# Key spreading and expert gating moved from DVE to ACT in an eight-tile decoder kernel, with a new order of steps

### Which function is being tuned?

```python
# a1
k = (kv_latent @ Wk_up.T).reshape(b, t, N_HEADS, HEAD_DIM)
scores = jnp.einsum('bqhd,bkhd->bhqk', q, k) * scale
...
# a2
kh = _split_heads(k @ Wk.T + bk)
scores = jnp.einsum('bhqd,bhkd->bhqk', qh, kh) / jnp.sqrt(jnp.float32(D_K))
scores = jnp.where(mask == 0, jnp.float32(NEG), scores)
...
# f1, 8 experts, 2 of them with a gate that is not zero
comb = jnp.where(topk_mask, w, jnp.zeros_like(w))
y = jnp.einsum('bsd,edf->bsef', x, expert_W) + expert_b
out = jnp.einsum('bsef,bse->bsf', y, comb) / K
```

### What does the change do?

ACT now spreads the keys of a1 and a2, with one instruction for each 128x128 part, where DVE used one instruction of 128x512. A column `a2_bkm` holds the bias of the a2 keys times the mask of each group. ACT also multiplies the expert outputs of f1 by the gates in all tiles, one instruction per expert. POOL sums tiles 0 to 4 as before; for tiles 5 to 7 DVE now sums the gated outputs. The table of costs has new numbers, LEAD goes from 4050 to 2250, a table NUDGE shifts each stage of each tile, and nearly all of DEFER is new, so the order of steps on every engine is another.

```diff
-                  ("a1_k", PE, ["a1_xTc"], "M a1_k"), ("a1_kbd", DVE, ["a1_k"])]
+                  ("a1_k", PE, ["a1_xTc"], "M a1_k"), ("a1_kbd", ACTE, ["a1_k"])]
...
-                  ("a2_k", PE, ["c_xTc", "f0_add"], "M a2_k"), ("a2_kbd", DVE, ["a2_k"])]
+                  ("a2_k", PE, ["c_xTc", "f0_add"], "M a2_k"), ("a2_kbd", ACTE, ["a2_k"])]
...
-    ("f1_y", PE, ["f1_p"], "S f1_y"), ("f1_mix", DVE, ["f1_y", "f1_gates"]),
+    ("f1_y", PE, ["f1_p"], "S f1_y"), ("f1_mix", ACTE, ["f1_y", "f1_gates"]),
...
     for t in range(SUMMED_BY_POOL, TILES):
-        engine, _, needs, takes = steps[("f1_mix", t)]
-        steps[("f1_mix", t)] = (engine, COST["f1_mix_all"], needs, takes)
         del steps[("f1_sum", t)]
+        put("f1_total", t, DVE, [("f1_mix", t)])
         steps[("f1_add", t)][2].remove(("f1_sum", t))
-        steps[("f1_add", t)][2].append(("f1_mix", t))
+        steps[("f1_add", t)][2].append(("f1_total", t))
...
+def nudge(step):
+
+    return NUDGE.get(step[0].split("_")[0], (0,) * TILES)[step[1]]
...
-    rank = {k: (LEAD * k[1] if k[0] in by_tile else 0) + DEFER.get(k[0], 0) - chain(k) for k in steps}
+    rank = {k: (LEAD * k[1] + nudge(k) if k[0] in by_tile else 0) + DEFER.get(k[0], 0) - chain(k) for k in steps}
...
-LEAD = 4050
+LEAD = 2250
+NUDGE = {
+    "a0": (1084, 1266, -1811, 513, 5, -3434, -6896, -1230),
+    "g0": (3095, 8770, -1159, -8725, 4471, -2131, -3544, -7296),
+    "f0": (-8563, 1819, 654, 1830, 1543, -133, 6074, 7559),
+    "a1": (2671, -750, -505, -12966, 8444, -2707, -2308, -23823),
+    "a2": (-7464, 5476, 0, 8389, -2915, -5292, 3233, 2154),
+    "f1": (1964, 6818, -2642, 1305, 14618, 2572, 0, -19782),
+}
...
                     act.wait_ge(*done("w_half", 0))
+                    act.activation(a2_bkm[:, :], W["within4"], ACT.Copy, scale=W["a2_bk"])
                     act.activation(a2_bqm[:, :], half2[:, :], ACT.Copy, scale=W["a2_bq"]).then_inc(did["w_bias"], 1)
...
+                def keys_wide(t):
+
+                    act.wait_ge(*filled("a1_k", t))
+                    act.wait_ge(*done("w_half", 0))
+                    ps = slot("a1_k", t)
+                    for c in range(2):
+                        for h in range(2):
+                            ins = act.activation(kbd_wide[t][:, c, h, :], ps[:, c * P:(c + 1) * P], ACT.Copy, scale=half2[:, h:h + 1])
+                    ins.then_inc(did["a1_kbd"], 1)
+
+                def context_keys_by_head(t):
+
+                    act.wait_ge(*filled("a2_k", t))
+                    act.wait_ge(*done("w_bias", 0))
+                    act.wait_ge(*done("f0_add", t))
+                    ps = slot("a2_k", t)
+                    for h in range(4):
+                        ins = act.activation(kbd[t][:, h, :], ps[:, 0:P], ACT.Identity, scale=W["within4"][:, h:h + 1],
+                                             bias=a2_bkm[:, h:h + 1])
+                    ins.then_inc(did["a2_kbd"], 1)
...
+                def gate_experts(t):
+
+                    act.wait_ge(*done("f1_gates", t))
+                    act.wait_ge(*filled("f1_y", t))
+                    y = slot("f1_y", t).rearrange("p (e d) -> p e d", e=E)
+                    for e in range(E):
+                        ins = act.activation(gated[t][:, e, :], y[:, e, :], ACT.Copy, scale=gates[t][:, e:e + 1])
+                    ins.then_inc(did["f1_mix"], 1)
+
...
-                def keys_wide(t):
-
-                    dve.wait_ge(*filled("a1_k", t))
-                    dve.wait_ge(*done("w_half", 0))
-                    src = slot("a1_k", t)[:, 0:2 * P].rearrange("p (c q) -> p c q", c=2)
-                    dve.tensor_tensor(kbd_wide[t], spread(src, 2, 2), spread(spread(half2[:, :], 1, 2), 3, P),
-                                      ALU.mult).then_inc(did["a1_kbd"], 1)
-
-                def keys_by_head(t):
-
-                    dve.wait_ge(*filled("a2_k", t))
-                    dve.wait_ge(*done("f0_add", t))
-                    weights(dve, 1)
-                    weights(dve, 4)
-                    src = slot("a2_k", t)[:, 0:P]
-                    dve.scalar_tensor_tensor(out=kbd[t], in0=spread(src, 1, 4), scalar=W["a2_bk"], in1=spread(W["within4"], 2, P),
-                                             op0=ALU.add, op1=ALU.mult).then_inc(did["a2_kbd"], 1)
-
...
-                def mix_experts(t):
-
-                    dve.wait_ge(*done("f1_gates", t))
-                    dve.wait_ge(*filled("f1_y", t))
-                    y = slot("f1_y", t).rearrange("p (e d) -> p e d", e=E)
-                    if t < SUMMED_BY_POOL:
-                        dve.tensor_tensor(gated[t], y, spread(gates[t], 2, D), ALU.mult).then_inc(did["f1_mix"], 1)
-                        return
-                    written = [0, 0]
-                    for e in range(E):
-                        i = e % 2
-                        total = gated[t][:, i, :]
-                        if e > 1:
-                            dve.wait_ge(dve_step, written[i])
-                        if e == 1:
-                            ins = dve.tensor_scalar(total, y[:, 1, :], gates[t][:, 1:2], None, ALU.mult)
-                        else:
-                            ins = dve.scalar_tensor_tensor(out=total, in0=y[:, e, :], scalar=gates[t][:, e:e + 1],
-                                                           in1=total if e else x[t], op0=ALU.mult, op1=ALU.add)
-                        steps[0] += 1
-                        written[i] = steps[0]
-                        ins.then_inc(dve_step, 1)
-                    dve.wait_ge(dve_step, steps[0])
-                    dve.tensor_tensor(hbuf[t], gated[t][:, 0, :], gated[t][:, 1, :], ALU.add).then_inc(did["f1_mix"], 1)
+                def total_experts(t):
+
+                    dve.wait_ge(*done("f1_mix", t))
+                    y = gated[t]
+                    link(dve.tensor_tensor(y[:, 0:4, :], y[:, 0:4, :], y[:, 4:8, :], ALU.add))
+                    link(dve.tensor_tensor(y[:, 0:2, :], y[:, 0:2, :], y[:, 2:4, :], ALU.add))
+                    link(dve.tensor_tensor(hbuf[t], x[t], y[:, 0, :], ALU.add))
+                    dve.tensor_tensor(hbuf[t], hbuf[t], y[:, 1, :], ALU.add).then_inc(did["f1_total"], 1)
```

More of the change, by code:

```diff
@@ L239, in all_steps @@
         steps[("a2_qm", t)][2].append(("w_bias", 0))
+        steps[("a2_kbd", t)][2].append(("w_bias", 0))
         steps[("a1_k", t)][2].append(("w_upc", 0))
@@ L283 @@
 COST = {
-    "p_xT": (879, 1061), "p_qk": (859, 1023), "p_sq": (863, 1037), "p_bias": (239, 399), "p_sk": (1725, 1966),
-    "r": (1929, 2076), "rt": (873, 1037), "a0_s": (1024, 1094), "w_lenT": (214, 283), "a0_v": (361, 452),
-    "w_qT": (202, 273), "a0_pT1": (437, 600), "a0_pT0": (437, 600), "w_cnT": (133, 223), "w_off": (572, 642),
[11 rows of a table removed]
-    "p_sqc": (598, 682), "w_len": (5255, 5340), "r_cb": (1203, 1288), "a0_vc": (610, 554), "w_cn": (1240, 1325),
[6 rows of a table removed]
-    "f1_add": (742, 828), "p_xTc": (476, 586), "p_own": (577, 687), "p_skc": (1033, 1143), "r_ca": (959, 1073),
[13 rows of a table removed]
-    "w_zero": (5304, 5337), "w_css": (515, 557), "w_table": (1439, 1474), "a0_qm": (571, 612), "a0_sub": (2286, 2326),
[5 rows of a table removed]
[L325 to L329, removed]
+    "p_xT": (1024, 1114), "p_qk": (859, 1021), "p_sq": (847, 1106), "p_bias": (303, 505), "p_sk": (1746, 1969),
+    "r": (1911, 2020), "rt": (923, 1037), "a0_s": (1015, 1094), "w_lenT": (213, 283), "a0_v": (281, 452),
+    "w_qT": (202, 272), "a0_pT1": (437, 601), "a0_pT0": (437, 600), "w_cnT": (152, 223), "w_off": (480, 570),
[11 rows of a table added]
+    "p_sqc": (598, 680), "w_len": (3811, 4926), "r_cb": (1203, 1288), "a0_vc": (582, 550), "w_cn": (1015, 1152),
[6 rows of a table added]
+    "f1_add": (738, 823), "p_xTc": (476, 586), "p_own": (578, 688), "p_skc": (1031, 1141), "r_ca": (964, 1074),
[13 rows of a table added]
+    "w_zero": (5293, 5327), "w_css": (526, 561), "w_table": (1385, 1420), "a0_qm": (571, 612), "a0_sub": (2384, 2324),
[5 rows of a table added]
+    "a2_k": (276, 440), "w_down": (202, 272), "w_downc": (148, 258), "w_up": (1037, 1127), "w_upc": (476, 586),
+    "a0_lift": (1130, 1218), "a0_max": (1126, 1209), "a2_lift": (1131, 1214), "a2_max": (1103, 1207),
+    "a2_sub": (2283, 2325), "f1_y": (1723, 1885), "f1_mix": (1900, 2000), "w_bx": (807, 883), "w_bv": (210, 281),
+    "w_bvc": (156, 266), "w_bo": (325, 488), "w_boc": (194, 278), "f1_sum": (3243, 3284), "w_load": (650, 3000),
+    "f1_total": (1500, 1590),
 }
@@ L424 @@
 TABLE_LOAD = 1283
-LEAD = 4050
+LEAD = 2250
+NUDGE = {
[6 rows of a table added]
+}
 FIRST = {"r": 2500}
 DEFER = {
[L428 to L431, removed]
-    "w_upc": -27937, "w_bx": 30000, "w_bv": 3480, "w_bvc": -5258, "w_bo": 4345, "w_boc": -30000, "w_load": 35,
-    "w_zero": -1083, "w_half": 8080, "w_bias": 9883, "w_table": 28086, "c_xT": 30000, "c_xTc": -4386, "rt": -30000,
[29 rows of a table removed]
```

(16 more changed lines are left out.)

### What did one profiled run look like?

How to read it: one execution, slowest core, us unless ns; L and a number is a source line. 1 busy time by engine, 2 the same in 40 slices (tenths; PEclk the granted TensorE clock), 3 DMA queues, 4 the chain that set the end, 5 groups by cost and what they waited for, 6 DMA issues and landing times.

```text
span 340.6 us, 13524 instructions; the slowest of 8 cores (335.2 to 340.6 us)
## 1 busy us (share of the span) xinstructions
PE 293.5 (86%) x5247; PEld 235.4 (69%) x5247; DVE 265.1 (78%) x783; ACT 239.4 (70%) x626; POOL 201.1 (59%) x423
## 2 busy tenths in 40 slices
PE   2999999997977898877997998998999998887681
PEld 1687667785867787776886886987779766654330
DVE  1466369796848494878699988789999999899994
ACT  2055678885788995989998798877998766554221
POOL 1940039986634819376757464778575476798532
PEclk9999999998599996989999999899999999997956
DMA  6500023331101010010101001000000000000000
GB/s 143 150 4 4 4 76 98 76 93 44 48 23 30 4 34 19 3 51 2 48 5 48 5 4 49 3 2 3 2 2 2 3 3 10 9 0 11 0 23 15
DMA packets 12694, 9.78 MB, mean 29 GB/s; under 512 B 1337, under 2 KB 12297, under 8 KB 12634
## 3 DMA queue, kind: packets, MB, share of 16 engines
q1 hardware_dynamic: 12634, 8.94, 10.0%
HBM read 5.29 MB, written 0.52 MB: 17 GB/s over the span
## 4 chain that ended last, share of the span: by engine, by line
PE 46%; DVE 29%; issue 10%; DMA 5%; ACT 5%; SPq 2%; POOL 2%; POOLq 0%; ACTq 0%; DVEq 0%
PE banks L1071 10%; PE banks L812 5%; PE banks L1056 5%; DVE rmax L1518 3%; PE banks L928 2%; DVE stat L1541 2%; SPq L723 2%; DMA pack<-in_pack 2%; PE banks L955 2%; PE banks L938 2%; ACT arena L1329 2%; PE banks L905 2%; PE banks L1132 2%; DVE hbuf L1551 2%; PE banks L1113 2%
## 5 line engine op out<-in xcount | busy, mean ns | idle before, releaser
L1329 ACT ACTIVATE arena<-banks 128x512 bf16<-128x512 f32 x80 | 45.0, 608 | 6.9 <-PE banks L1056 4.5
L1071 PE MATMUL banks<-arena 128*64 128x64 bf16 x1920 | 38.2, 199 | 5.9 <-issue 4.9
L1071 PEld LDWEIGHTS banks<-arena 128*64 128x64 bf16 x1920 | 35.2, 114 | 9.7 <-issue 8.1
L1872 POOL TENSOR_TENSOR slab<-slab,rmax 128x256 f32<-128x256 f32 x64 | 37.4, 614 | 7.0 <-DVE rmax L1518 7.0
L1860 POOL TENSOR_SCALAR rstd<-mv 128x1 f32<-128x1 f32 x56 | 12.4, 221 | 46.6 <-DVE mv L1542 44.6
L1861 POOL TENSOR_TENSOR rstd<-rstd,mhalf 128x1 f32<-128x1 f32 x56 | 31.6, 564 | 4.7
L1884 POOL TENSOR_TENSOR arena<-slab,hbuf 128x320 f32<-128x320 f32 x32 | 26.4, 858 | 11.9 <-ACT slab L1340 7.7
L1896 POOL TENSOR_TENSOR arena<-slab,mix 128x320 f32<-128x320 f32 x32 | 23.5, 774 | 16.2 <-DVE mix L1667 16.2
L1276 ACT ACTIVATE x<-hbuf,mv,rstd 128x128 f32<-128x128 f32 x48 | 23.7, 502 | 13.1 <-POOL mv L1865 12.8
L1340 ACT COPY slab<-banks 128x320 f32<-128x320 f32 x64 | 26.6, 434 | 7.8 <-PE banks L1071 6.8
L1056 PE MATMUL banks<-arena,spread 81*128 81x128 f16 x320 | 27.1, 232 | 2.7 <-ACT arena L1329 0.9
(11 more groups left out here) (247 smaller groups left out, 802.7 us busy)
## 6 DMA issues: line engine op xcount, KB each, us to landing
pack<-in_pack SPq DMA_DIRECT2D x10, 200.0 KB, 2.5
arena<-arena SPq DMA_DIRECT2D x16, 96.0 KB
arena<-arena SPq DMA_DIRECT2D x16, 94.5 KB
pack<-in_pack SPq DMA_DIRECT2D x1, 568.5 KB, 6.5
x<-in_x SPq DMA_DIRECT2D x2, 256.0 KB, 4.2
slab<-in_ctx SPq DMA_DIRECT2D x1, 512.0 KB, 7.5
out<-x SPq DMA_DIRECT2D x8, 64.0 KB, 1.5
pack<-in_pack SPq DMA_DIRECT2D x1, 464.5 KB, 5.4
```

The lines of the kernel that those rows point to most:

```text
L1071: mm = pe.matmul(ps[b * S:(b + 1) * S, k * 64:(k + 1) * 64], onehot[t][:, n % 4 * NK + k, b * S:(b + 1) * S], rhs, start=(part == 0), stop ...
L1329: act.activation(onehot[t][:, at:at + 4, :].rearrange("p n q -> p (n q)"), ps, ACT.Relu).then_inc(did[f"g0_hot{u}"], 1)
L1872: ins = pool.tensor_tensor(by_head[:, at], by_head[:, at], spread(rmax[t][:, at], 2, S), ALU.subtract)
```

### How fast was the old version?

| quantity | value |
| --- | --- |
| time, median of 3 runs | 343.96 us (342.69 to 344.93) |
| profiled execution, own time | 342.87 us |
| its span on the slowest core | 340.6 us |
| PE busy | 293.5 us (86%) |
| DVE busy | 265.1 us (78%) |
| ACT busy | 239.4 us (70%) |
| POOL busy | 201.1 us (59%) |
| chain that ended last | PE 46%, DVE 29%, issue 10% |

### What happened to the run time?

Change in run time: +2.3%.

The changed kernel takes 351.07 us (349.19 to 354.23, 4 runs) against 343.91 us before: 1.0227 times as long, with a 95% interval of 1.0161 to 1.0293. It is slower, by 1.6 to 2.9%, where 337.0 us was forecast. Times are medians; the ratios leave out slow runs, in which the cores had a lower clock or the time was over 1.5% above the fastest: one of the kernel with only the new order (364.92 us), and one of the kernel before in the experiments (346.02 us).

A forecast was written before the change was run, and what follows sets the result against it. PE was taken to set the pace until about 250 us, with DVE as tight from then on. The terms were 343.96 - 6 + 1.2 + 1 - 3, about 337 us; forecast 337.0 us, between 328 and 345.

The forecast's parts named there:

- The step that failed: Whole order, chiefly issue gaps and the last 21 us: the new order may close gaps, taken as 3 us gained.
- The step on the keys: Key spreads moved to ACT, largely where it is 43 of 50 us busy: no gain, 1 us lost through later scores.
- The step on DVE's relief: After 250 us: 6 us won of DVE's 11 us relief, PE limiting; last tile's longer gating and sum lose 1.2 us.
- The step on busy times: Whole kernel: DVE falls by some 20 us; ACT gains 37 us, from 239 to about 276, under PE's 293.
- The rival: Where key spreads land: ACT becomes the bound, PE waits for evacuated banks, near 349 us; slower by over 1% had 0.16.

### Why was the prediction wrong?

**What the time is made of.** The main cause of the loss is the new order of steps, and in it the place of the last stage, the mixture of experts. The order has seven of eight tiles compute their gates of that stage after 300 us, where the kernel before had five. Over the cores, the time from the last a2 scores to the end was 38.3 to 39.3 us before and 47.9 to 48.6 us after, while the last scores came a little earlier (median 297.6 for 300.0 us). So the loss lies behind the last scores. With the new order and all work on the old engines that stretch was 56.2 us and the kernel took 360.0 us against 342.3, 1.0535 times (1.0494 to 1.0575). The moves to ACT give back 8.9 us, or 10.5 measured against the kernel before beside each; of this the gating has 8 us, all of it in that stretch.

A kernel with the old order up to there and the old engines, in which only the last stage of seven tiles was planned behind the last scores, took 354.5 us against 342.4 and had 54.3 us behind them. So the delay of the last stage, with the end that the scheduler then makes of it, costs 12 us by itself. Some 4 of these are a lower clock of PE just after 300 us (0.50 of full speed), which the changed kernel doesn't have (1.00). In that stretch the chain that ended last is mostly short DVE steps: 18.9 us of them before, 30.6 after the change, 36.6 with the new order alone. DVE does them one after another.

**The step that failed: 3 us of gain for the new order.** This is the step that turned the sign. I read PE's idle time at the end as room, and gave the new order a gain without a row of it. With all work on its old engines it lost 17.7 us. The kernels held a sign of it: their own function `schedule()` returns the planned length, which is 303.7 us before and 311.6 us for the changed kernel, 7.9 us longer (by tables of costs that differ a little), and 7.2 us were measured. What the diff did show was LEAD, the head start of a tile over the next, going from 4050 to 2250. With less of it, an early tile's last stage has less precedence over a late tile's a2. The plans bear this out in part: with 4050 put back and all else as changed, `schedule()` puts the gates of four tiles ahead of the last a2 scores, not of one, but that plan is 333.0 us long. No kernel with it was run, so how much LEAD has of the loss, beside the new tables DEFER and NUDGE, stays open.

**The step on the keys: no gain, a loss of 1 us.** In the new order the sign was wrong and the size small: with the keys back on DVE the changed kernel took 352.95 us, so moving them was worth 2 us, or 3.5 measured against the kernel before beside each. In the old order the same move cost 12.6 us (355.07 against 342.43), by later a2 scores. ACT's load at 200 to 250 us, 48.3 of 50 us, looked like the new bound and wasn't: with the keys back it fell to 40.2 us, and the kernel was no faster.

**The step on DVE's relief: 6 us won at the end, less 1.2 us for a longer last tile.** In the new order this came out near: with the gating back on DVE the kernel took 356.9 us, 5.8 more (by the ratios, 8). But I had reckoned it for the old order, where DVE was busy 46.84 of 50 us, and there the gating's move alone lost 10.9 us; that the size fits in the other order is luck. A busy engine's relief is worth time only if the order gives the others something to do with it. In the old order the steps went in front of other work in ACT's queue, where one gating of 2.1 us waited for another and DVE for the second.

**The step on busy times: DVE down by 20 us, ACT up to 276.** ACT came to 271.5 us. Eight gating instructions took 2.18 us and the sum 1.64, where 2.2 and 1.5 were estimated. DVE fell by only 11.5 us. With the old order and the moves it fell by 15.8 (249.3 us); with the new order and no moves it rose by 4.6 (269.7 us, the same 783 instructions). Part of the shortfall is DVE instructions that last longer next to POOL; see the last section.

**The rival.** The way to the slower side was named at 349 us, near the measured 351, but for the wrong reason, a full ACT that makes PE wait; that the number is near is luck. The right one, a worse order, wasn't among the cases, and the range of 328 to 345 us missed.

What stays open: the moves and the order are not additive (either order does worse with the engines that it wasn't made for), so "17.7 lost, 8.9 regained" is one way of counting. By the other way the moves lose 22.3 us in the old order and the new order gives 13.5 back. What doesn't hang on the count is where the changed kernel loses: behind the last a2 scores, on every core. Why cores 1 and 6 were 6 us behind the others in the profiled run wasn't tested. They were so already at the last a2 scores (303.0 and 303.8 us, the others 296.4 to 297.8); their clock at 50 to 100 us was 0.90, where the six others had 1.00, and at 150 to 200 us it was 0.86, where those had 0.89 to 0.93.

### What carries over to other kernels?

A fixed order of steps and the engines of those steps are one design. An experiment or a change that splits them can cost several per cent: here one group of steps moved in the old order cost 11 to 13 us of 342, in a kernel whose busiest engine had 14% of its time idle. Before giving a new order any gain, play its plan and compare its length, and look where it puts the last stage of the early tiles: the work that they leave behind the last long stage lengthens the end, here by 10 us in the changed kernel.

### What did the runs show of the hardware?

A DVE instruction with two inputs in SBUF can take three times as long beside a POOL instruction. On core 6 after the change:

```profile
339.02 0.72 POOL L1914 TENSOR_TENSOR slab<-slab 128x256 f32<-128x256 f32 x1 [2.00 <-ACT slab L1384]
339.12 0.70 DVE L1736 SCALAR_TENSOR_TENSOR mix<-mix,pack 128x64 f32<-128x64 f32 x1
339.70 0.72 POOL L1915 TENSOR_TENSOR slab<-slab 128x256 f32<-128x256 f32 x1
339.86 0.65 DVE L1737 SCALAR_TENSOR_TENSOR mix<-mix 128x64 f32<-128x64 f32 x1
340.43 0.28 DVE L1577 TENSOR_TENSOR hbuf<-banks,hbuf 128x128 f32<-128x128 f32 x1
340.50 0.72 POOL L1916 TENSOR_TENSOR slab<-slab 128x256 f32<-128x256 f32 x1
```

The same two steps in the kernel before, for one tile, when POOL had only columns of 128x1 to do:

```profile
326.08 0.23 DVE L1726 SCALAR_TENSOR_TENSOR mix<-mix,pack 128x64 f32<-128x64 f32 x1
326.20 0.57 POOL L1861 TENSOR_TENSOR rstd<-rstd,mhalf 128x1 f32<-128x1 f32 x1
326.34 0.22 DVE L1727 SCALAR_TENSOR_TENSOR mix<-mix 128x64 f32<-128x64 f32 x1
```

Beside the POOL instructions of 128x256, DVE's instruction starts after POOL's and ends just behind its end. Beside the one of 128x1 it takes its usual 0.22 us, though it lies within POOL's 0.57. The third DVE line after the change has one input in PSUM and takes its usual 0.28 us, though POOL works beside it. The Trainium skill, "SBUF — State Buffer", section "SBUF: two separate sides", has a lock on the port pair that DVE and GpSimd share, held for a whole instruction and taken against DVE operations with two SBUF inputs when the GpSimd one reads SBUF. The rows after the change agree; the pair before, beside POOL's 128x1, shows no such wait. So how long a DVE step lasts depends on the order too: the mean of this second step was 280 ns before, 388 after the change and 402 with the new order alone. With the new order alone DVE was busy 4.6 us longer for the same 783 instructions. How much of the 17.7 us hangs on this was not measured by itself.
